# A convolution pipeline on eight cores: the matches of a tile are transposed by a DMA instead of by TensorE and ScalarE

## The chip, the cores and the metric

The kernel runs on the 8 cores of one Trainium2 chip. Each core takes one image of the batch and never talks to another. The time is the device time of the slowest core, in microseconds (us). A profiled execution also gives a trace of each core, and the rows below are from the slowest one, core 5.

## The reference

The input is x, (8, 32, 32, 256). Two blocks follow each other, each on a group-normalised x and added to it.

The first block is attention over overlapping 8x8 windows (stride 4, 8 heads). The second block is the one that the change touches. With `feat` the 1024 pixels of an image as 256-vectors, it computes

```python
norm = feat / jnp.maximum(jnp.linalg.norm(feat, axis=-1, keepdims=True), 1e-12)
A = jnp.einsum('bnc,cc,bcm->bnm', norm, W, jnp.swapaxes(norm, 1, 2))
A = A.reshape(b, n, t, nd)
top_A = jnp.argmax(A, axis=-1)
top_feat = local_feat[jnp.arange(b)[:, None, None], jnp.arange(t)[None, None, :], top_A]
```

so for each of 1024 pixels, and in each of the 32 image rows, the most similar of the row's 32 pixels is picked. Over the 32 picked vectors runs a depthwise convolution of 7 taps (26 outputs), then a layer norm over the 256 channels, a leaky ReLU, and the mean over the 26 outputs.

## The kernel before

Up to about 185 us of the trace a core does the attention block. Then comes the **table stage** (to about 232 us): 26 tables of 512 columns are built from the features and the convolution's taps, each as a float16 high part and a float16 low part (`table(n)`). Then comes the **group stage**, to the end.

The pixels are handled in 8 **tiles** of 128. A tile has 26 convolution outputs, taken two at a time, so 13 **pairs** (`pair(g)`, 104 in all), and two pairs make a **group** (52 groups, 6.5 for a tile). Per pair TensorE does four 128x512 matmuls of `ot` or `ot_mix` (the picks as 0/1 matrices) with the tables, into one of 5 PSUM banks. Per group, each engine does, in its own order of instructions:

- ScalarE (`group`, L1202): squares of both pairs (four 256-column pieces with a sum, L1199), the Prelu of the group two before (`z_ring`, 1024 columns, L1211), and a square root (L1214).
- VectorE (L1022): a reciprocal (L1026), then four 256-column pieces that scale and shift PSUM into `z_ring` (L1033). After that the PSUM banks are free, and a pair g of TensorE waits for the pieces of pair g - 5 (L727).
- GpSimd (`add`, L1279): adds most pairs into `acc`, three groups later. Two pairs a tile are summed by TensorE instead (`sum_up`, L736). At a tile's end `acc` is folded (L1291), VectorE takes the sum (`take_sum`, L1013), and GpSimd finishes the tile (L1298, L1301).

Beside this, the picks of a coming tile are found by the **near** stages. They are `sim0` and `sim1` (TensorE: six 128x512 matmuls each into banks 5 and 6, L383 to L385; VectorE: maximum per row, L992, and `eq`, a float16 0/1 matrix of 128x1024, L997); `turn` (TensorE: eight 128x128 transposes of `eq` into bank 5, L706; ScalarE: copy to `eq_t`, L1188); `count` (TensorE: two matmuls that count the earlier matches, into banks 5 and 6, L712; VectorE: keep the first match, `ot`, L1003); and `mix` (a rearranged copy `ot_mix`, on ScalarE for tiles 0 and 1, L1191, and on GpSimd for the others, L1275).

Where each near stage stands is written out by hand, in one list (`order`, from `conv_order`, L109) that all four engines follow:

```python
NEAR_STAGES = {"sim0": 0, "sim1": 1, "turn": 3, "count": 4, "mix": 6}
NEAR_FIRST = {7: (0, "sim0"), 9: (0, "sim1"), 11: (0, "turn"), 13: (0, "count"), 16: (0, "mix"), 19: (1, "sim0"), 22: (1, "sim1")}
NEAR_SECOND = {0: "turn", 2: "count", 4: "mix"}
def near_start(tile):
    return tile * PAIRS // 2 - NEAR_BEFORE
```

`NEAR_FIRST` puts a stage of tile 0 or 1 after a table, `NEAR_SECOND` one of tile 1 after a group. For tiles 2 to 7, with s = `near_start(tile)` = 4, 10, 17, 23, 30, 36, a stage is done after group s + its number. The distance from one s to the next is thus 6, 7, 6, 7, 6 groups. The first sim of a tile waits for `ot` of the tile before, as it reuses the bank of its count (L694).

The queue of SP issues DMAs in order: the moves of the first block, then for each tile a wait for its output and its store (L368 to L373).

Of the kernel before, what the change touches and what calls it, by code (L numbers as in the profile page):

```python
# [6 lines left out]
F16 = mybir.dt.float16  # L7
ALU = mybir.AluOpType
ACT = mybir.ActivationFunctionType
# [4 lines left out]
P = 128  # L14
PIX = ROWS * COLS
TILES = PIX // P
# [27 lines left out]
Y_BANKS, NEAR_BANK = 5, 5  # L44
# [6 lines left out]

TERMS = 32

NEAR_STAGES = {"sim0": 0, "sim1": 1, "turn": 3, "count": 4, "mix": 6}
NEAR_BEFORE = 9

NEAR_FIRST = {7: (0, "sim0"), 9: (0, "sim1"), 11: (0, "turn"), 13: (0, "count"), 16: (0, "mix"), 19: (1, "sim0"), 22: (1, "sim1")}
NEAR_SECOND = {0: "turn", 2: "count", 4: "mix"}
KEYS_AFTER = [3, 4, 5, 6]


# [81 lines left out]
def build(nc, d, out):  # L143
    ctx = ExitStack()
    with ctx:
# [62 lines left out]
        ident_h = sb("ident_h", [P, P], F16)  # L208
# [21 lines left out]
        eq = sb("eq", [P, ROWS, COLS], F16)  # L230
        eq_t = sb("eq_t", [P, TILES, P], F16)
# [27 lines left out]
        def col(i, n=1, p=P):  # L259
# [6 lines left out]
        ps = ctx.enter_context(nc.psum_tensor("ps", [P, 8, 512], F32))  # L266
# [7 lines left out]
            pv_ready attn_ready at_ready at_hi_ready at_lo_ready res_cleared moved_even moved_odd x2_ready  # L274
            ft_ready feat_act feat_dve nrm_ready nrm_inverse kn_ready knt_ready kn_hi_ready kn_lo_ready hi_ready lo_ready
            mk_ready m_ready mt_ready mt_copied f_mixed_ready g_ready table_ready g_summed f_hi_ready f_lo_ready
            a_ready a_eq et_ready et_copied count_ready ot_ready ot_mixed y_ready y_std y_rstd z_even z_odd l_ready l_added acc_folded l_summed sum_taken
            out_ready last_out_ready stored_even stored_odd dve_own act_own pool_own"""
        S = {n: sem(n) for n in names.split()}
        stored = [S["stored_even"], S["stored_odd"]]  # L280
# [43 lines left out]
        @block.sync  # L324
        def _(sp):
            def load(dst, src, signal):
                sp.dma_start(dst, src).then_inc(S[signal], 16)
            load(params[:], d["params"], "params_loaded")
            load(ident[:], d["ident"], "ident_loaded")
            for w in range(STRIDE):  # L330
                sp.dma_start(x_pix[w:P:STRIDE], d["x"][:, w:COLS:STRIDE]).then_inc(S["x_loaded"], 16)
            load(rel[:, 0:HD], d["rel"], "rows_loaded")
            load(rows[:, 0:2, :], d["rows"], "rows_loaded")
            load(group_avg[:], d["group_avg"], "sel_loaded")
            load(w_in, d["w_qkv"], "w_in_loaded")
            load(sel, d["sel"], "sel_loaded")
            load(sel_t[:], d["sel_t"], "consts_loaded")
            load(own_rows[:], d["own_rows"], "consts_loaded")
            load(earlier_in, d["earlier"], "consts_loaded")
            load(sides, d["sides"], "consts_loaded")  # L340
            load(b_out[:], d["b_out"], "consts_loaded")
            load(sign_at[:], d["sign_at"], "consts_loaded")
            load(bias_at[:], d["bias_at"], "consts_loaded")
            for a in range(HEADS // 2):
                at = a % 2 * 2 * HD
                load(w_out[a * HD:(a + 1) * HD], d["w_out"][at:at + 2 * HD, a // 2].rearrange("(r e) s n -> e r s n", r=2), "w_out_loaded")

            def stage(b):

                sp.dma_start(u_in[:, b % U_RING].rearrange("p h n -> p (h n)"),  # L350
                             x_tok[b * 16:b * 16 + 32].rearrange("p a h n -> p a (h n)")).then_inc(u_staged[b % U_RING], 16)

            def move(b):

                sp.wait_ge(S["pj_copied"], result_use(b) + 1)
                if b == 1:
                    sp.wait_ge(S["res_cleared"], 1)
                sp.dma_start((res_even if b % 2 == 0 else res_odd)[b * 16:b * 16 + 32], res_sb[:, b % 2, :]).then_inc(moved[b % 2], 16)
            sp.wait_ge(S["tok_ready"], 4)
            for b in range(U_RING):  # L360
                stage(b)
            for b in range(BANDS):
                if b + U_RING < BANDS:

                    sp.wait_ge(S["v_ready"], (b + 1) * NS)
                    stage(b + U_RING)
                move(b)
            for t in range(TILES):  # L368
                if t < TILES - 1:
                    sp.wait_ge(S["out_ready"], t + 1)  # L370
                else:
                    sp.wait_ge(S["last_out_ready"], 1)
                sp.dma_start(out[:, t * STRIDE:(t + 1) * STRIDE, :], out_sb[:, t % 2, :]).then_inc(stored[t % 2], 16)  # L373
            for u in range(2):
                sp.wait_ge(stored[u], TILES // 2 * 16)

        @block.tensor
        def _(pe):
            mm, tr = nc.tensor.matmul, nc.tensor.transpose
# [53 lines left out]
            for ci in range(CH):  # L433
                ins = tr(ps[0:TAPS, 4, ci * P:(ci + 1) * P], cv[:, ci, :], ident[:])
# [209 lines left out]
            for t in range(TILES):  # L644
                for ci in range(CH):
                    ins = mm(small[:, 16 + t * TAPS:16 + (t + 1) * TAPS], xn[:, ci, t * P:(t + 1) * P], cv_mean[:, ci, :],
                             start=(ci == 0), stop=(ci == CH - 1))
# [40 lines left out]
            def near(tile, stage):  # L688
                halves = [ps[:, NEAR_BANK + n, :] for n in range(2)]
                if stage in ("sim0", "sim1"):  # L690

                    n = int(stage == "sim1")
                    if tile:
                        pe.wait_ge(S["ot_ready"], 2 * tile - 1 + n)  # L694
                    else:
                        pe.wait_ge(S["lo_ready"], 2 + 2 * n)
                        pe.wait_ge(S["kn_lo_ready"], 2 + 2 * n)
                    at = slice(n * 512, n * 512 + 512)
                    for ci in range(CH):
                        q = slice(tile * P, (tile + 1) * P)  # L700
                        ins = three(halves[n], xn_hi[:, ci, q], xn_lo[:, ci, q], kn_hi[:, ci, at], kn_lo[:, ci, at], ci == 0, ci == CH - 1)
                    ins.then_inc(S["a_ready"], 1)
                elif stage == "turn":
                    pe.wait_ge(S["a_eq"], tile * 2 + 2)
                    for t in range(TILES):
                        ins = tr(halves[0].bitcast(F16)[:, t * P:(t + 1) * P], eq[:, 4 * t:4 * t + 4, :], ident_h[:])  # L706
                    ins.then_inc(S["et_ready"], 1)
                elif stage == "count":

                    pe.wait_ge(S["et_copied"], tile + 1)  # L710
                    for n in range(2):
                        mm(halves[n], earlier[:], eq_t[:, n * 4:n * 4 + 4, :], start=True, stop=True).then_inc(S["count_ready"], 1)  # L712

# [50 lines left out]
        def _(dve):  # L764
# [221 lines left out]
            def near(tile, stage):  # L986
                if stage in ("sim0", "sim1"):

                    n = int(stage == "sim1")
                    dve.wait_ge(S["a_ready"], tile * 2 + n + 1)  # L990
                    sim = ps[:, NEAR_BANK + n, :].rearrange("p (t j) -> p t j", j=COLS)
                    own(V.tensor_reduce(a_max[:, n], sim, AX.X, ALU.max))  # L992
                    at = slice(n * (ROWS // 2), (n + 1) * (ROWS // 2))
                    if tile:

                        dve.wait_ge(S["et_ready"], tile)
                    V.tensor_tensor(eq[:, at], sim, a_max[:, n].unsqueeze(2).broadcast_to([P, ROWS // 2, COLS]), ALU.is_equal).then_inc(S["a_eq"], 1)  # L997
                elif stage == "count":

                    for n in range(2):  # L1000
                        dve.wait_ge(S["count_ready"], tile * 2 + n + 1)
                        at = slice(n * 4, n * 4 + 4)
                        V.scalar_tensor_tensor(ot[:, tile % 2, at, :], ps[:, NEAR_BANK + n, :].rearrange("p (t n) -> p t n", n=P), 1.0, eq_t[:, at, :],  # L1003
                                               ALU.is_equal, ALU.mult).then_inc(S["ot_ready"], 1)
# [39 lines left out]
        def _(act):  # L1044
            A = nc.scalar.activation
# [137 lines left out]

            def near(tile, stage):
                u = tile % 2
                if stage == "turn":
                    act.wait_ge(S["et_ready"], tile + 1)
                    A(eq_t[:].rearrange("p t n -> p (t n)"), ps[:, NEAR_BANK, :].bitcast(F16), ACT.Copy).then_inc(S["et_copied"], 1)  # L1188
                elif stage == "mix" and tile < 2:
                    act.wait_ge(S["ot_ready"], tile * 2 + 2)  # L1190
                    A(ot_mix[0:64, u], ot[0:64, u, 2:2 + MIXED, :], ACT.Copy)  # L1191
                    A(ot_mix[64:P, u], ot[64:P, u, 0:MIXED, :], ACT.Copy).then_inc(S["ot_mixed"], 1)
# [190 lines left out]
```

## Time and profile before

| | |
|---|---|
| runs, median (lowest to highest) | 390.1 us (388.02 to 396.34) |
| the profiled execution | 388.46 us |
| its span on core 5, from first to last instruction | 386.7 us |
| spans of the other cores | 378.1 to 381.8 us |
| TensorE busy | 350.9 us, 91% |
| VectorE busy | 282.5 us, 73% |
| ScalarE busy | 270.7 us, 70% |
| GpSimd busy | 173.2 us, 45% |

Busy is the share of the span in which an engine has an instruction under way. The shares are means over stages with different limits. The matmuls are pipelined, so a row of TensorE overlaps the next, and the distance from start to start is what one costs. The same holds for the short rows of ScalarE.

### The profile page before, as it was taken

Reading aid. Unit: us, or ns where it says so; the run is one execution under the profiler, and the core shown is the slowest. Engines: PE = TensorE matmul, PEld = TensorE weight load, DVE = VectorE, ACT = ScalarE, POOL = GpSimd, SP = SyncE. Lnnn points to the kernel's source line nnn. Section 1 sums busy time; section 2 is a strip of 40 time slices with the busy share of each in tenths; the row PEclk is TensorE's granted clock in tenths of the full one; section 3 lists DMA queues with packets and bytes.
Section 4 is the critical chain, followed back from the end, with each engine's and each line's share of the span. In section 5 each row is a group of like instructions: output and inputs, shape, how many; then the busy total and the mean of one; then the engine's idle time right before and its main releaser. Section 6 shows DMA issues by size and latency. Waiting matters only on the chain.

```text
span 386.7 us, 7416 instructions; the slowest of 8 cores (378.1 to 386.7 us)
## 1 busy us (share of the span) xinstructions
PE 350.9 (91%) x2691; PEld 204.3 (53%) x2691; DVE 282.5 (73%) x646; ACT 270.7 (70%) x791; POOL 173.2 (45%) x164
## 2 busy tenths in 40 slices
PE   5699999999999998879899999989899989997955
PEld 5564467676766666679633334444444444443424
DVE  1786378776777775487648977879888979888773
ACT  1243397576757666311784639999999999999991
POOL 0470000000000000002799901578998999899984
PEclk9955599999999999999759999999999999999998
DMA  5330001022020101110000000000000000000000
GB/s 161 92 68 15 0 3 29 20 38 41 17 58 2 29 3 29 29 27 2 0 3 0 0 0 2 2 0 2 15 14 2 14 1 15 0 17 0 14 2 27
DMA packets 5682, 7.63 MB, mean 20 GB/s; under 512 B 1025, under 2 KB 3716, under 8 KB 5646
## 3 DMA queue, kind: packets, MB, share of 16 engines
q1 hardware_dynamic: 5646, 7.16, 7.8%
q8 instruction: 21, 0.34, 0.4%
q14 instruction: 15, 0.12, 0.1%
HBM read 2.44 MB, written 1.05 MB: 9 GB/s over the span
## 4 chain that ended last, share of the span: by engine, by line
PE 51%; ACT 31%; DVE 14%; issue 3%; DMA 1%; SPq 0%; DVEq 0%
ACT junk L1199 13%; ACT z_ring L1211 7%; PE ps L676 6%; PE ps L383 6%; PE ps L385 5%; PE ps L384 5%; PE ps L578 4%; DVE z_ring L1033 3%; PE ps L390 3%; PE ps L672 2%; PE ps L552 2%; PE ps L517 2%; PE ps L539 2%; ACT big L1084 2%; DVE x L921 2%
## 5 line engine op out<-in xcount | busy, mean ns | idle before, releaser
L1287 POOL TENSOR_TENSOR acc<-z_ring,acc 128x512 f32<-128x512 f32 x69 | 87.6, 1270 | 15.5 <-ACT z_ring L1211 8.5
L1033 DVE SCALAR_TENSOR_TENSOR z_ring<-ps,ssq,rows_bc 128x256 f32<-128x256 f32 x208 | 86.3, 478 | 1.8
L1199 ACT ACTIVATE junk<-ps 128x256 f16<-128x256 f32 x208 | 81.1, 468 | 0.8 <-PE ps L734 0.5
L1253 POOL TENSOR_TENSOR xn_lo<-xn,xn_hi 128x512 f16<-128x512 f32 x4 | 5.0, 1268 | 153.3 <-DVE xn_hi L939 153.3
L1211 ACT ACTIVATE z_ring<-z_ring 128x1024 f32<-128x1024 f32 x52 | 60.0, 1159 | 1.1 <-DVE z_ring L1033 1.1
L1199 ACT ACTIVATION_READ_ACCUMULATOR junk<-ps 128x1 f32 x208 | 58.3, 293 | 0.0
L731 PE MATMUL ps<-big,ot 128*128 128x512 f16 x104 | 39.5, 380 | 7.4 <-DVE z_ring L1033 7.4
L732 PE MATMUL ps<-big,ot 128*128 128x512 f16 x104 | 39.4, 379 | 0.0
L1084 ACT ACTIVATE big<-ps,own_rows 128x448 f16<-128x448 f32 x28 | 16.2, 630 | 25.6 <-PE ps L385 25.6
L871 DVE TENSOR_TENSOR big<-ps,big 128x256 f16<-128x256 f32 (+1 forms) x28 | 11.0, 392 | 25.7 <-ACT big L1110 25.7
L1270 POOL TENSOR_TENSOR z_ring<-w_taps,feat 128x512 f32<-128x512 f32 x20 | 26.6, 1357 | 2.8 <-DVE feat L958 2.8
L676 PE MATMUL ps<-z_ring,ident 128*128 128x512 f32 x40 | 25.7, 727 | 0.0
L1026 DVE RECIPROCAL ssq<-ssq 128x4 f32<-128x4 f32 x52 | 9.0, 174 | 22.5 <-ACT ssq L1214 22.5
L744 PE MATMUL ps<-z_ring,ident 128*128 128x256 f32 x76 | 20.6, 406 | 3.1 <-DVE total L1013 2.8
L731 PEld LDWEIGHTS ps<-big,ot 128*128 128x128 f16 x104 | 10.1, 97 | 25.1 <-DVE z_ring L1033 12.9
L383 PE MATMUL ps<-z_ring,w_hi 128*128 128x448 f16 x56 | 22.3, 399 | 0.9 <-ACT w_taps L1055 0.9
L1098 ACT ACTIVATE vals<-ps 64x256 f32<-64x256 f32 x49 | 18.6, 380 | 6.4 <-PE ps L385 6.0
L889 DVE SCALAR_TENSOR_TENSOR big<-ps,own_rows,big 128x448 f16<-128x448 f32 x28 | 17.8, 679 | 7.1 <-ACT big L1084 6.9
L384 PE MATMUL ps<-z_ring,w_hi 128*128 128x448 f16 x56 | 22.2, 397 | 0.0
L390 PE MATMUL ps<-ident 128*128 128x128 f32 x124 | 18.0, 312 | 4.6 <-DMA ident<-in_ident 4.6
L385 PE MATMUL ps<-z_ring,w_lo 128*128 128x448 f16 x56 | 22.1, 395 | 0.0
L1092 ACT ACTIVATE big<-big 128x512 f32<-128x512 f32 (+1 forms) x28 | 16.1, 576 | 7.7 <-DVE big L862 7.1
(210 smaller groups left out, 848.7 us busy)
## 6 DMA issues: line engine op xcount, KB each, us to landing
z_ring<-z_ring SPq DMA_DIRECT2D x7, 256.0 KB, 4.0
x_pix<-in_x SPq DMA_DIRECT2D x4, 256.0 KB, 4.7
res_even<-z_ring SPq DMA_DIRECT2D x4, 256.0 KB, 4.0
out<-out_sb SPq DMA_DIRECT2D x8, 128.0 KB, 2.1
feat<-in_w_qkv SPq DMA_DIRECT2D x1, 768.0 KB, 7.4
res_odd<-z_ring SPq DMA_DIRECT2D x3, 256.0 KB, 4.0
feat<-in_w_out SPq DMA_DIRECT2D x4, 64.0 KB, 3.1
group_avg<-in_group_avg SPq DMA_DIRECT2D x1, 128.0 KB
```

Of the source, the lines that this page charges most:

```text
L383: mm(o, a_hi, b_hi, start=first, stop=False)
L384: mm(o, a_hi, b_lo, start=False, stop=False)
L385: return mm(o, a_lo, b_hi, start=False, stop=last)
L390: mm(ps[:, PV_BANK, 0:P], ident[:], ident[:], start=True, stop=True)
L676: ins = mm(bank, ident[:], g_ring[:, n % GR, :], start=False, stop=True)
L731: mm(y, first, f_hi[:, a, 0, :], start=True, stop=False)
L732: mm(y, first, f_lo[:, a, 0, :], start=False, stop=False)
L1033: last = V.scalar_tensor_tensor(z_ring[:, slot, u, at], ps[:, pair_bank(2 * p + u), at], ssq[:, slot, 2, n:n + 1], rows_bc[:, 0, :], ALU.m ...
L1199: last = A(junk[:, g % 4 * 2 + o, :], ps[:, pair_bank(g), o * C:(o + 1) * C], ACT.Square, accum_out=ssq[:, g // 2 % ZR, 0, n:n + 1])
L1211: A(z, z, ACT.Prelu, alpha=NEG_SLOPE).then_inc(S["l_ready"], 1)
L1270: G.tensor_tensor(g, w_taps[:, 2 * pat:2 * pat + 2, :], src.unsqueeze(1).broadcast_to([P, 2, C]), ALU.mult).then_inc(S["g_ready"], 1)
L1287: G.tensor_tensor(acc[:, u, :], *terms, ALU.add).then_inc(S["l_added"], 1)
```

## The change

The transposes on TensorE (`turn`) and the copy on ScalarE go. In their place SP's queue issues one transposing DMA for a tile, from `eq` to `eq_t`, once both halves of `eq` are written and the picks of the tile before no longer need `eq_t`. TensorE's count waits for that DMA, and so does VectorE before it overwrites `eq` for the next tile. For tiles 2 to 7 `count` moves from group s + 4 to s + 5 and `mix` from s + 6 to s + 7; for tile 0 they move from after tables 13 and 16 to after 14 and 17; for tile 1 they stay after groups 2 and 4. On SP the DMA of tile t + 3 stands ahead of the store of tile t.

```diff
-NEAR_STAGES = {"sim0": 0, "sim1": 1, "turn": 3, "count": 4, "mix": 6}
+NEAR_STAGES = {"sim0": 0, "sim1": 1, "count": 5, "mix": 7}
-NEAR_FIRST = {7: (0, "sim0"), 9: (0, "sim1"), 11: (0, "turn"), 13: (0, "count"), 16: (0, "mix"), 19: (1, "sim0"), 22: (1, "sim1")}
-NEAR_SECOND = {0: "turn", 2: "count", 4: "mix"}
+NEAR_FIRST = {7: (0, "sim0"), 9: (0, "sim1"), 14: (0, "count"), 17: (0, "mix"), 19: (1, "sim0"), 22: (1, "sim1")}
+NEAR_SECOND = {2: "count", 4: "mix"}
...
+            def turn(tile):
+                sp.wait_ge(S["a_eq"], tile * 2 + 2)
+                if tile:
+                    sp.wait_ge(S["ot_ready"], tile * 2)
+                sp.dma_start_transpose(eq_t[:], eq[:].rearrange("p r c -> p (r c)")).then_inc(S["eq_turned"], 16)
+            for t in range(3):
+                turn(t)
             for t in range(TILES):
+                if t + 3 < TILES:
+                    turn(t + 3)
                 if t < TILES - 1:
                     sp.wait_ge(S["out_ready"], t + 1)
...
-                elif stage == "turn":
-                    pe.wait_ge(S["a_eq"], tile * 2 + 2)
-                    for t in range(TILES):
-                        ins = tr(halves[0].bitcast(F16)[:, t * P:(t + 1) * P], eq[:, 4 * t:4 * t + 4, :], ident_h[:])
-                    ins.then_inc(S["et_ready"], 1)
                 elif stage == "count":
-                    pe.wait_ge(S["et_copied"], tile + 1)
+                    pe.wait_ge(S["eq_turned"], (tile + 1) * 16)
...
                     if tile:
-                        dve.wait_ge(S["et_ready"], tile)
+                        dve.wait_ge(S["eq_turned"], tile * 16)
...
-                if stage == "turn":
-                    act.wait_ge(S["et_ready"], tile + 1)
-                    A(eq_t[:].rearrange("p t n -> p (t n)"), ps[:, NEAR_BANK, :].bitcast(F16), ACT.Copy).then_inc(S["et_copied"], 1)
-                elif stage == "mix" and tile < 2:
+                if stage == "mix" and tile < 2:
```

## Rows read from the trace of the kernel before

**Rows 1.** Busy time by stage: engines' us (instructions), TensorE clock, DMA share, GB/s.

```profile
200.00:230.00 30.00, 30.00 (x96) 10.57 (x95) 25.54 (x37) 15.87 (x26) 23.19 (x18) 0.97 0.00 0
290.00:320.00 30.00, 28.10 (x138) 13.41 (x139) 25.27 (x66) 29.80 (x111) 26.85 (x26) 1.00 0.02 5
```

**Rows 2.** Timeline of ScalarE, tile 4: start, us, engine, line, instruction [idle before <-releaser].

```profile
290.47 1.06 ACT L1211 ACTIVATE z_ring<-z_ring 128x1024 f32<-128x1024 f32 x1
291.60 1.02 ACT L1188 ACTIVATE eq_t<-ps 128x1024 f16<-128x1024 f16 x1
292.51 0.39 ACT L1199 ACTIVATE junk<-ps 128x256 f16<-128x256 f32 x1
...
295.07 0.42 ACT L1199 ACTIVATE junk<-ps 128x256 f16<-128x256 f32 x1
...
303.16 0.38 ACT L1199 ACTIVATE junk<-ps 128x256 f16<-128x256 f32 x1 [0.18 <-PE ps L734]
```

**Rows 3.** Timeline of TensorE around the same tile.

```profile
290.36 0.62 PE L706 MATMUL ps<-ident_h,eq 128*128 128x128 f16 x8 [0.66 <-DVE eq L997]
290.82 0.38 PE L731 MATMUL ps<-big,ot 128*128 128x512 f16 x1
...
293.41 0.59 PE L712 MATMUL ps<-eq_t,earlier 128*128 128x512 f16 x2
293.84 0.38 PE L731 MATMUL ps<-big,ot 128*128 128x512 f16 x1
...
297.77 0.39 PE L383 MATMUL ps<-kn_hi,xn_hi 128*128 128x512 f16 x1 [0.31 <-DVE ot L1003]
...
299.08 0.38 PE L731 MATMUL ps<-big,ot 128*128 128x512 f16 x1
...
302.75 0.38 PE L734 MATMUL ps<-big,ot_mix 128*128 128x512 f16 x1
```

**Rows 4.** Timeline of VectorE around the same tile.

```profile
289.62 0.69 DVE L997 TENSOR_TENSOR eq<-ps,a_max 128x512 f16<-128x512 f32 x1
...
295.46 1.66 DVE L1033 SCALAR_TENSOR_TENSOR z_ring<-ps,ssq,rows_bc 128x256 f32<-128x256 f32 x4
297.03 1.28 DVE L1003 SCALAR_TENSOR_TENSOR ot<-ps,eq_t 128x512 f16<-128x512 f32 x2
298.23 0.17 DVE L1026 RECIPROCAL ssq<-ssq 128x4 f32<-128x4 f32 x1
```

**Rows 5.** Timeline of VectorE and TensorE in the table stage, tile 0.

```profile
212.59 0.69 DVE L997 TENSOR_TENSOR eq<-ps,a_max 128x512 f16<-128x512 f32 x1
...
213.34 0.62 PE L706 MATMUL ps<-ident_h,eq 128*128 128x128 f16 x8
213.90 0.39 PE L672 MATMUL ps<-row_terms,mean_terms_t 32*128 32x512 f16 x1
...
216.55 0.59 PE L712 MATMUL ps<-eq_t,earlier 128*128 128x512 f16 x2
```

**Rows 6.** Tile 1: VectorE's last half of eq, and ScalarE's group 3.

```profile
230.53 0.69 DVE L997 TENSOR_TENSOR eq<-ps,a_max 128x512 f16<-128x512 f32 x1
...
240.62 0.40 ACT L1199 ACTIVATE junk<-ps 128x256 f16<-128x256 f32 x1
```

**Rows 7.** Timeline of GpSimd, 296.5 to 314.7 us: the only two rows with a wait.

```profile
297.69 1.26 POOL L1287 TENSOR_TENSOR acc<-z_ring 128x512 f32<-128x512 f32 x1 [0.52 <-ACT z_ring L1211]
...
311.98 2.68 POOL L1287 TENSOR_TENSOR acc<-z_ring,acc 128x512 f32<-128x512 f32 x2 [0.24 <-ACT z_ring L1211]
```

**Rows 8.** DMA issues (KB each, us to landing) and the hardware queue's packets.

```profile
z_ring<-z_ring SPq DMA_DIRECT2D x7, 256.0 KB, 4.0
out<-out_sb SPq DMA_DIRECT2D x8, 128.0 KB, 2.1
...
q1 hardware_dynamic: 5646, 7.16, 7.8%
```

**Rows 9.** One source line: the store's DMA instructions on SP's queue, ns.

```profile
L373 SPq DMA_DIRECT2D out<-out_sb x8: 538/539/568, 271.5 to 384.2; - x8
```

More of the change, by code:

```diff
@@ L276, in build @@
             mk_ready m_ready mt_ready mt_copied f_mixed_ready g_ready table_ready g_summed f_hi_ready f_lo_ready
-            a_ready a_eq et_ready et_copied count_ready ot_ready ot_mixed y_ready y_std y_rstd z_even z_odd l_ready l_added acc_folded l_summed sum_taken
+            a_ready a_eq eq_turned count_ready ot_ready ot_mixed y_ready y_std y_rstd z_even z_odd l_ready l_added acc_folded l_summed sum_taken
             out_ready last_out_ready stored_even stored_odd dve_own act_own pool_own"""
```

## The prediction, made before the change was run

> **What bounds the kernel now.** I read the busy time by stage first, then the timelines of single engines, because the whole-span shares (TensorE 91%, ScalarE 70%) hide the order of the limits. In the table stage TensorE is busy for all 30 us of a 30 us stretch. In the group stage ScalarE has 29.8 of 30 and TensorE 28.1 [rows 1]. The timeline of ScalarE shows what that means: its instructions follow each other without a gap. One group costs 2.56 us (292.51 to 295.07), and the copy of `eq_t` holds it for 0.91 us (291.60 to 292.51) [rows 2]. Three groups after 295.07 it should start at 302.75, and it starts at 303.16, on a product of TensorE: 0.41 us lost [rows 2].
>
> That product is late because of a chain. TensorE's first matmul of the next tile's `sim0`, at 297.77, waited for `ot` [rows 3], VectorE made `ot` at 297.03 straight after the scaling that began at 295.46 [rows 4], and from 297.77 TensorE works without a pause until the product is there. GpSimd is nearly full too. A tile takes 6.5 x 2.56 + 0.91 + about 0.5 = 18.0 us, and in it GpSimd waits only 0.52 + 0.24 us [rows 7]. TensorE's clock is at its upper level in this stretch (1.00, 2.4 GHz) [rows 1].
>
> **The change, part by part.** I write D for the time from the end of the last `eq` to the landed transpose.
>
> *The copy on ScalarE.* It goes for 7 tiles in the group stage (1 to 7): 7 x 0.91 = -6.4 us, on the engine that sets the pace. Tile 0's copy stands in the table stage, where TensorE sets the pace: 0.
>
> *The transposes on TensorE.* In tile 0 they hold it for 0.56 us (213.34 to 213.90) on the bound engine [rows 5]: -0.6 us. In the group stage they cost 0.46 us and a wait of 0.66 for `eq` [rows 3], in an engine with slack at that place: 0. If ScalarE ever caught up, that would be the reserve.
>
> *`count` one group later.* VectorE now makes `ot` after the scaling of group s + 5, not s + 4. `sim0` of the next tile waits for `ot`, and its place in the order has not moved. Now it starts 2.70 us after ScalarE's group s + 5 (295.07 to 297.77) [rows 2, 3]; then it starts 2.70 + 2.56 = 5.26 us after it. Where the next tile's s is 6 groups on, `sim0` stands right after group s + 6, and TensorE cannot do the pairs of s + 7 before it. `sim0` takes six matmuls (two take 0.43 us [rows 3]) = 1.3, and the pair to its readable product 1.06 (four matmuls from start to start but one, 0.65, and the last one's 0.38; 302.75 + 0.38 = 303.13 is when ScalarE goes on [rows 2, 3]). So the product is there at 5.26 + 2.36 = 7.62, and ScalarE wants it at 5.12. After the next sim the distance from `sim0` to the product of s + 8 is 303.16 - 297.77 = 5.39: it starts at 10.65 where a free ScalarE is at 7.68. So 2.97 us are lost where 0.41 are lost now: +2.56 us. The distances 4-10, 17-23 and 30-36 are of that kind: 3 x 2.56 = +7.7 us. Where it is 7 groups, `sim0` comes after the pairs of s + 7, as late relative to `ot` as it now is in the 6-group case: about 0.4 us lost, as now. Tile 1's stages keep their places: 0. VectorE's work for `ot` is the same, and so are the two counting matmuls.
>
> *`mix` one group later.* GpSimd's 1.7 us copy then follows the adds of group s + 4. The pairs that read it are in s + 9 or s + 10, and in the tight case (s + 9) the 2.5 us stall above comes before them. Cost 0; without that stall the cover would be a few tenths of a us, and it could cost up to those 1.7 us for three tiles.
>
> *SP's queue.* It is idle in these stages. The transpose of t + 3 becomes ready at about group s + 2, the store behind it at GpSimd's finish, and no store is the end of the chain except the last one, which has no transpose behind the seventh in front of it. 0.
>
> *The DMA, D.* No row has a transposing DMA. The nearest are the 128 KB store, 2.1 us, and 256 KB from SBUF to SBUF, 4.0 us [rows 8]. The matrix is 256 KB. I take 2.1 as the lower bound. For the upper bound, the queue's 5646 packets took 7.8% of 16 engines' 386.7 us, 85 ns each [rows 8]; a row of a 128x128 block has 256 bytes, so 1024 such pieces are 64 on an engine, 5.5 us, and with 2.1 us of landing 7.6 us. If blocks go singly it is more (second rival). I take D = 5.5, between 4.0 and 7.6.
>
> What D may be, tile by tile. With the copy gone ScalarE's group s + 6 starts at 291.60 + 2 x 2.56 = 296.72; the count (0.43) and a pair (1.06) must come before, so the DMA must land by 295.2. `eq` ends at 289.62 + 0.69 = 290.31 [rows 4]. So D up to 4.9 costs nothing; in tiles 2, 4 and 6 the stall after it absorbs 2.5 us more, so 7.4. In tiles 3, 5 and 7, whose own sims come late against ScalarE by some 0.9 us, it is 5.8. Tile 1: `eq` ends at 231.22, ScalarE's group 3 comes at 240.62 - 0.91 = 239.71 [rows 6], less 1.49: 7.0. Tile 0: `eq` ends at 213.28. TensorE reaches the count at 216.55 - 0.56 + one table (two took 213.90 to 216.55, so 1.33) = 217.3 [rows 5]. So 4.0, and each us more is a us of the bound engine. At D = 5.5 only tile 0 pays: +1.5 us.
>
> **Sum.** -6.4 - 0.6 + 7.7 + 1.5 = +2.2 us. The profiled execution took 388.46 us, 1.6 under the median of the runs, 390.1. Against that median: 392.3, say 392. For D from 2.1 to 7.3 the sum goes from +0.7 to 3 x 1.5 + 0.3 + 3.3 + 0.7 = +8.8, and a few us lie in the stall being smaller than I make it. This case's own range is 387 to 399.
>
> **Rivals.**
>
> *First: the later `ot` does not hold ScalarE, and the copy's time is gained.* For it: ScalarE is the fullest engine of the group stage [rows 1]. Against it: the wait of `sim0` for `ot` is there already [rows 3], and a group's delay is six times the 0.41 us that is lost. It would give up to -7.0 us. GpSimd limits that: 0.76 us of waits a tile [rows 7], over six tiles -4.6, and some more out of its six-deep ring. So about -5: 385.
>
> *Second: the transpose is slow, and TensorE waits for it in front of the count.* Behind that wait stand the pairs of group s + 6, then ScalarE. It decides from D of about 7.3. It comes out so if the eight 128x128 blocks are moved one after another: with only an issue of 0.54 us between them [rows 9] 8 x 0.54 + 2.1 = 6.4, with a whole landing each 8 x 2.1 = 16.8, middle about 10. At D = 10: tiles 3, 5, 7 cost 4.2 each, tiles 2, 4, 6 2.6 each, tile 1 3.0, tile 0 6.0, with the rest +0.7: +30, 420 us. At D = 8: 6.6 + 1.8 + 1.0 + 4.0 + 0.7 = +14, 404 us. For it: no row shows small pieces moving fast. Against it: 256 KB lands in 4.0 us. The Trainium skill speaks for this rival: its page VectorE: DVE Perf Modes, section The three transpose paths, gives a DMA transpose of one 128x128 block 1309 ns where TensorE takes 390 ns; eight blocks in a row would be an estimate of 10.5 us by that page. No row here shows a DMA transpose; TensorE's eight took 0.46 us from start to start [rows 3], so its part of that comparison is far from what this trace pays for one. The Trainium skill's page DMA: Bandwidth & Descriptors, section Latency and other measured facts, gives 261 GB/s for a transpose with a broken-up layout, by which 256 KB would be an estimate of 1 us plus the fixed part, and the sum +0.7.
>
> *Third: the change does not do what it says,* the copy or the transposes staying. The order's list leaves no place for them. 1%.
>
> **Chances and range.** Forecast 0.54, first rival 0.14, second 0.31, third 0.01. A measurement of this kernel tells about 2% (7.8 us) from no change. Faster by over 2% needs more than the first rival's whole gain: 0.03. Slower by over 2% is the second rival and a sliver of the forecast: 0.33. Within 2%: 0.64. The range for 8 in 10 takes in the first rival's 385 and the second up to D of 9 (+22, 412), and leaves out 1 to 2 in 10 beyond it: 384 to 412.
>
> **What would show it.** (1) ScalarE's rows of L1188 and TensorE's of L706 are gone, and one DMA a tile stands on SP; its time to landing is most of D. (2) In the timeline of TensorE the first L383 of tiles 3, 5 and 7 waits for `ot` by some 2.5 us and ScalarE idles as long behind it; in tiles 4 and 6 it hardly does. If those waits are absent, the first rival holds. (3) In front of L712 TensorE waits 1 to 2 us in tile 0 and little elsewhere; waits of several us in every tile mean the second rival. (4) `z_ring` additions of GpSimd wait longer than 0.8 us a tile. The forecast fails if D is over 7.3 us, or if TensorE gets the pairs of group s + 7 done in front of `sim0`.

## The result, and the profile after

The changed kernel takes 390.6 us (median of 20 runs, 387.38 to 391.75), the kernel before, timed beside it, 387.91 us (20 runs). Some executions of any kernel here fall in a slower state of the chip, and every ratio is formed from the others alone; it is therefore not quite the quotient of the two medians. The ratio is 1.0096, 95% interval 1.0068 to 1.0124: the change makes the kernel about 1% slower, 3.7 us. The forecast was 2.2 us more, 392 us, in a range of 384 to 412. The profiled execution has a span of 389.3 us, on core 6 (before: 386.7 us, on core 5).

The page of the changed kernel: span, busy time, the DMA queue, and then the issues with KB and us to landing. (The last line is from the list of DMAs. The lines L383, L712, L734, L997, L1003, L1199 and L1211 of the kernel before are now L394, L718, L740, L1003, L1009, L1202 and L1214.)

```profile
span 389.3 us, 7295 instructions; the slowest of 8 cores (380.9 to 389.3 us)
PE 345.9 (89%) x2627; PEld 200.5 (52%) x2627; DVE 281.5 (72%) x646; ACT 264.1 (68%) x783; POOL 173.0 (44%) x164
q1 hardware_dynamic: 14094, 9.26, 10.5%
eq_t<-eq SPq DMA_TRANSPOSE x8, 3.1
```

The work has gone where the change says. ScalarE has 8 instructions and 6.6 us less (270.7 to 264.1), TensorE 64 matmuls less. The DMA takes 8448 packets more (5646 in [rows 8]), and lands 3.1 us after its issue.

What came instead stands in the timeline of ScalarE (core 6, the waits for a product of TensorE in the group stage, but for one of 0.16 us at its start; the number in brackets is the wait).

```profile
264.37 0.38 ACT L1202 ACTIVATE junk<-ps 128x256 f16<-128x256 f32 x1 [4.03 <-PE ps L740]
267.39 0.38 ACT L1202 ACTIVATE junk<-ps 128x256 f16<-128x256 f32 x1 [0.19 <-PE ps L740]
285.95 0.38 ACT L1202 ACTIVATE junk<-ps 128x256 f16<-128x256 f32 x1 [0.18 <-PE ps L740]
301.49 0.38 ACT L1202 ACTIVATE junk<-ps 128x256 f16<-128x256 f32 x1 [2.34 <-PE ps L740]
304.51 0.38 ACT L1202 ACTIVATE junk<-ps 128x256 f16<-128x256 f32 x1 [0.19 <-PE ps L740]
323.06 0.39 ACT L1202 ACTIVATE junk<-ps 128x256 f16<-128x256 f32 x1 [0.18 <-PE ps L740]
338.60 0.38 ACT L1202 ACTIVATE junk<-ps 128x256 f16<-128x256 f32 x1 [2.34 <-PE ps L740]
341.62 0.38 ACT L1202 ACTIVATE junk<-ps 128x256 f16<-128x256 f32 x1 [0.19 <-PE ps L740]
```

Before, the longest of these waits on core 5 was 0.18 us [rows 2]. Now there are three long ones, at tiles 3, 5 and 7, and only 0.2 us at the tiles between. Behind each stands a wait of TensorE, and behind that one `ot`. The timelines of TensorE and VectorE around the second of them:

```profile
299.12 0.39 PE L394 MATMUL ps<-kn_hi,xn_hi 128*128 128x512 f16 x1 [2.44 <-DVE ot L1009]
...
296.80 1.66 DVE L1039 SCALAR_TENSOR_TENSOR z_ring<-ps,ssq,rows_bc 128x256 f32<-128x256 f32 x4
298.38 1.28 DVE L1009 SCALAR_TENSOR_TENSOR ot<-ps,eq_t 128x512 f16<-128x512 f32 x2
```

These are the rows of [rows 3, 4] again, with the wait of `sim0` grown from 0.31 to 2.44 us.

The first of the three stalls is 4.03 us, not 2.34. The timeline of TensorE there, and the busy time by stretches (columns as in [rows 1]), show why:

```profile
260.32 0.49 PE L394 MATMUL ps<-kn_hi,xn_hi 128*128 128x512 f16 x1 [2.86 <-DVE ot L1009]
260.60 0.63 PE L395 MATMUL ps<-kn_lo,xn_hi 128*128 128x512 f16 x1
261.02 0.63 PE L396 MATMUL ps<-kn_hi,xn_lo 128*128 128x512 f16 x1
...
250.00:260.00 10.00, 6.26 (x29) 2.83 (x26) 8.22 (x22) 10.00 (x40) 9.16 (x8) 1.00 0.14 26
260.00:270.00 10.00, 9.68 (x38) 4.25 (x38) 6.71 (x16) 5.74 (x22) 5.88 (x7) 0.83 0.00 0
```

After the wait the matmuls follow each other at 0.43 us and not at 0.22: the clock is at its lower level (1.2 GHz) up to about 263.6 us, and the stretch has a mean of 0.83. Over all 8 cores, 9 of the 24 long waits are followed by such a fall; before, no core had one between 220 and 350 us.

The length from the first to the last square of ScalarE says what the change did to the group stage, with the tail left out. The source line of core 1 (ns min/median/max, first and last start), of the kernel before and, in the second fence, of the changed one:

```profile
L1199 ACT ACTIVATE junk<-ps x208: 365/443/756, 227.3 to 368.9; 128x256 f16<-128x256 f32 x104
```

```profile
L1202 ACT ACTIVATE junk<-ps x208: 364/418/750, 226.0 to 369.7; 128x256 f16<-128x256 f32 x104
```

That is 141.6 us before and 143.7 after. The other cores fit a pattern, read from the same line of each. Before, all eight have 141.3 to 141.6. After, the two cores without a fall have 143.4 and 143.7, the three with one 144.9 to 145.2, the three with two 146.6 to 147.0. So the change costs 2.1 us in this stage on an undisturbed core, and each fall 1.5 to 1.8 more. The start of the group stage differs much more from core to core, by 8 to 10 us in both kernels, so the slowest core (6) is slow in part for reasons that are not the change's.

### The profile page after: what moved, and what is told of

Same layout as the page of the kernel before. It is cut to its first block, busy times and chain, and to the rows that moved or that the text cites. A ratio compares the mean times of both kernels' runs of the same rounds, so it can differ in the third digit from the quotient of the medians.

```text
span 389.3 us, 7295 instructions; the slowest of 8 cores (380.9 to 389.3 us)
## 1 busy us (share of the span) xinstructions
PE 345.9 (89%) x2627; PEld 200.5 (52%) x2627; DVE 281.5 (72%) x646; ACT 264.1 (68%) x783; POOL 173.0 (44%) x164
## 3 DMA queue, kind: packets, MB, share of 16 engines
q1 hardware_dynamic: 14094, 9.26, 10.5%
HBM read 2.44 MB, written 1.05 MB: 9 GB/s over the span
## 4 chain that ended last, share of the span: by engine, by line
PE 46%; ACT 33%; DVE 14%; issue 4%; POOL 3%; DMA 0%; POOLq 0%; DVEq 0%
ACT junk L1202 13%; ACT z_ring L1214 8%; PE ps L394 6%; PE ps L396 5%; PE ps L395 5%; PE ps L589 4%; PE ps L687 4%; POOL acc L1290 3%; DVE z_ring L1039 2%; PE ps L563 2%; PE ps L528 2%; PE ps L457 2%; PE ps L750 2%; PE ps L550 2%; ACT big L1090 2%
## 5 line engine op out<-in xcount | busy, mean ns | idle before, releaser
L1202 ACT ACTIVATE junk<-ps 128x256 f16<-128x256 f32 x208 | 80.5, 453 | 10.0 <-PE ps L740 9.8
L1214 ACT ACTIVATE z_ring<-z_ring 128x1024 f32<-128x1024 f32 x52 | 59.2, 1145 | 1.1 <-DVE z_ring L1039 1.1
L1202 ACT ACTIVATION_READ_ACCUMULATOR junk<-ps 128x1 f32 x208 | 55.4, 278 | 0.0
L737 PE MATMUL ps<-big,ot 128*128 128x512 f16 x104 | 39.9, 383 | 9.3 <-DVE z_ring L1039 8.5
L738 PE MATMUL ps<-big,ot 128*128 128x512 f16 x104 | 39.7, 381 | 0.0
L1273 POOL TENSOR_TENSOR z_ring<-w_taps,feat 128x512 f32<-128x512 f32 x20 | 25.2, 1288 | 2.8 <-DVE feat L964 2.8
L750 PE MATMUL ps<-z_ring,ident 128*128 128x256 f32 x76 | 21.7, 423 | 2.8 <-DVE total L1019 2.8
L687 PE MATMUL ps<-z_ring,ident 128*128 128x512 f32 x40 | 23.9, 680 | 0.0
L394 PE MATMUL ps<-z_ring,w_hi 128*128 128x448 f16 x56 | 22.3, 399 | 0.9 <-ACT w_taps L1061 0.9
L740 PE MATMUL ps<-big,ot 128*128 128x512 f16 x56 | 21.2, 379 | 0.0
```

The source lines that it names most:

```text
L394: mm(o, a_hi, b_hi, start=first, stop=False)
L687: ins = mm(bank, ident[:], g_ring[:, n % GR, :], start=False, stop=True)
L737: mm(y, first, f_hi[:, a, 0, :], start=True, stop=False)
L738: mm(y, first, f_lo[:, a, 0, :], start=False, stop=False)
L750: ins = mm(small[:, tile % 2 * C:(tile % 2 + 1) * C], ident[:], z_ring[:, g // 2 % ZR, g % 2, o * C:(o + 1) * C], start=(g == mine[0] and ...
L1202: last = A(junk[:, g % 4 * 2 + o, :], ps[:, pair_bank(g), o * C:(o + 1) * C], ACT.Square, accum_out=ssq[:, g // 2 % ZR, 0, n:n + 1])
```

## The experiments

Two theories stood against each other. **Theory 1**: the cost is the later count, by the wait of `sim0` for `ot`. **Theory 2**: it is the DMA, its latency or its traffic. All ratios are to the kernel before on the same chip, with the 95% interval.

**The order alone.** The kernel before, without a DMA:

```diff
-NEAR_STAGES = {"sim0": 0, "sim1": 1, "turn": 3, "count": 4, "mix": 6}
+NEAR_STAGES = {"sim0": 0, "sim1": 1, "turn": 3, "count": 5, "mix": 7}
```

and for tile 0 after tables 14 and 17.

> The kernel before, with its transposes on TensorE and its copy on ScalarE, but with count and mix one group later, as in the change. Theory 1 (the cost of the change is the first sim of tiles 3, 5 and 7 waiting for ot, which the move of count delays by a group): three stalls of ScalarE of 2.3 to 2.5 us each appear as in the changed kernel, with no gain against them, so 7 to 9 us slower than the kernel before, ratio 1.018 to 1.024. Theory 2 (the cost is the DMA, its latency or its traffic): no DMA here, so ratio 1.000 within 0.003.

Measured: 402.1 us, ratio 1.0358 (1.0288 to 1.0427), 13.9 us slower where 7 to 9 were expected. The timelines of ScalarE and, in the last line, of TensorE, core 7:

```profile
263.52 0.39 ACT L1199 ACTIVATE junk<-ps 128x256 f16<-128x256 f32 x1 [4.00 <-PE ps L734]
...
304.14 0.38 ACT L1199 ACTIVATE junk<-ps 128x256 f16<-128x256 f32 x1 [4.03 <-PE ps L734]
...
344.55 0.38 ACT L1199 ACTIVATE junk<-ps 128x256 f16<-128x256 f32 x1 [3.81 <-PE ps L734]
...
259.48 0.61 PE L383 MATMUL ps<-kn_hi,xn_hi 128*128 128x512 f16 x1 [2.93 <-DVE ot L1003]
```

The stalls come with the order and without any DMA, in the places of theory 1. Their sum is larger than expected, since here each of the three waits (2.93 us on TensorE, 2.4 to 2.9 in the changed kernel) is followed by a fall of the clock on this core: 11.8 us of stalls. Over all cores 22 of the 24 waits are followed by one, and the group stage is 152.7 to 154.5 us long, 12.7 us longer on the mean than before. Three later sims at the forecast 2.56 us make 7.7 of it, and 2.75 falls a core at 1.7 us another 4.7. Theory 2 is out as the cause of the loss.

**The DMA alone.** The changed kernel with its stages back:

```diff
-NEAR_STAGES = {"sim0": 0, "sim1": 1, "count": 5, "mix": 7}
+NEAR_STAGES = {"sim0": 0, "sim1": 1, "count": 4, "mix": 6}
```

and for tile 0 after tables 13 and 16.

> The changed kernel with count and mix at the places of the kernel before (4 and 6; after tables 13 and 16): the transpose by DMA alone. Theory 1: the stalls of 2.3 us are gone; the transpose takes about 3.5 us from eq to landing where TensorE and ScalarE can cover 2.4 in tiles 2, 4 and 6 and 3.3 in tiles 3, 5 and 7, so TensorE waits in front of the count, 3 x 1.1 + 3 x 0.2 us, and tile 0 pays 0.8; against 7.0 us of gain that is 2 to 3 us faster than before, ratio 0.993 to 0.996. Theory 2: the DMA's latency was hidden only by the later count, so it is slower than the changed kernel, ratio over 1.015.

Measured: 386.27 us, ratio 0.9943 (0.9895 to 0.9992). The timeline of TensorE, core 1, counts of tiles 2, 3 and 4:

```profile
253.72 0.60 PE L718 MATMUL ps<-eq_t,earlier 128*128 128x512 f16 x2 [0.23 <-DMA eq_t<-eq]
...
270.46 0.60 PE L718 MATMUL ps<-eq_t,earlier 128*128 128x512 f16 x2 [1.06 <-DMA eq_t<-eq]
...
289.82 0.60 PE L718 MATMUL ps<-eq_t,earlier 128*128 128x512 f16 x2 [0.23 <-DMA eq_t<-eq]
```

The size was right (0.23 and 1.1 us), but on the wrong tiles: the 1.1 us stand at tiles 3, 5 and 7. I had given those the longer cover, and they have the shorter one. From the end of `eq` to the moment when TensorE has nothing else to do before the count it is 2.1 us there and 2.95 at tiles 2, 4 and 6. The timeline of TensorE shows why: at tiles 2, 4 and 6 a sum over a pair (`sum_up`) stands directly ahead of the count, at 3, 5 and 7 it stands a group earlier.

```profile
288.56 1.03 PE L750 MATMUL ps<-z_ring,ident 128*128 128x256 f32 x4
```

The DMA alone is a gain.

**The traffic alone.** The kernel before, plus

```diff
+                sp.dma_start_transpose(eq_spare[:], eq[:].rearrange("p r c -> p (r c)")).then_inc(S["eq_turned"], 16)
```

for each tile, into a spare buffer.

> The kernel before, which keeps its transposes and its copy, plus the same eight transposing DMAs into a spare buffer that nothing reads; only VectorE's overwrite of eq waits for them too. Theory 1: the DMA's traffic costs nothing, ratio 1.000 within 0.003, and instructions of VectorE, ScalarE and GpSimd keep their lengths. Theory 2 (traffic of the 256-byte pieces slows the engines' access to SBUF): ratio 1.005 or more, with longer instructions beside the transfers.

Measured: 388.46 us, ratio 1.0003 (0.9956 to 1.0051). No cost is seen; the interval leaves room for up to 0.5%, wider than the 0.003 that I expected. The group stage leaves less room: it is 141.3 to 141.6 us long on the eight cores, as without these DMAs.

**The changed kernel again.**

> The changed kernel again, on the chip of the other three, to be compared with them. Both theories: ratio 1.007 to 1.012.

Measured: 390.45 us, ratio 1.0069 (1.0023 to 1.0114).

**The clock.** The changed kernel, with matmuls that nothing reads in most of the wait, into the bank of the next pair, which by then is free:

```diff
+                    if n == 0 and tile in (3, 5, 7):
+                        g = 2 * (near_start(tile) + 1)
+                        pe.wait_ge(S["z_even" if g % 2 else "z_odd"], (g - Y_BANKS) // 2 + 1)
+                        for _ in range(FILL):
+                            mm(ps[:, pair_bank(g), :], earlier[:], eq_t[:, 0:4, :], start=True, stop=True)
```

> The changed kernel, with nine matmuls of 128x512 that nothing reads (into the free bank of the pair that comes next) ahead of the first sim of tiles 3, 5 and 7, so that TensorE is busy for 1.9 of the 2.4 us in which it waits for ot. Theory A (in some of those waits TensorE's clock falls to its lower level, and that makes 4.0 us of a stall of 2.3): the granted clock stays 1.00 on all cores from 220 to 360 us, every one of the three stalls of ScalarE is 2.3 us, and the time is 1 to 3 us under the changed kernel's, ratio to the kernel before 1.000 to 1.004. Theory B (the clock has nothing to do with the wait): stalls of 4 us stay, ratio 1.007 to 1.010.

Measured: 387.74 us, ratio 1.0000 (0.9971 to 1.0029). The granted clock is 1.00 on all 8 cores in each 20 us stretch from 220 to 360 us. On core 7 the wait of TensorE is down to 0.92 us, and ScalarE waits as long as before, as it should; timelines of both:

```profile
258.13 0.39 PE L395 MATMUL ps<-kn_hi,xn_hi 128*128 128x512 f16 x1 [0.92 <-DVE ot L1016]
...
260.50 0.38 ACT L1209 ACTIVATE junk<-ps 128x256 f16<-128x256 f32 x1 [2.34 <-PE ps L747]
...
334.72 0.38 ACT L1209 ACTIVATE junk<-ps 128x256 f16<-128x256 f32 x1 [2.34 <-PE ps L747]
```

So useless matmuls make the kernel some 0.7 to 1% faster than the changed one, by ratios from different chips. That does not make the clock the whole loss: the group stage is 143.3 to 143.5 us long on all eight cores, what the two undisturbed cores of the changed kernel had, and 2.0 us longer than before. The ratio of 1.0000 (up to 1.0029) does not show these 2 us in full; why not was not tried.

**The wait of the sims taken away, the change's count kept.** Sims of tiles 3, 5 and 7 a group later:

```diff
-                     if p == near_start(tile) + n)
+                     if p == near_start(tile) + n + (tile % 2 == 1 and stage in ("sim0", "sim1")))
```

> The changed kernel, with both sims of tiles 3, 5 and 7 one group later, so that each tile's first sim stands two groups after the count before it. Theory 1: the three stalls of 2.3 us and the falls of the clock are gone; the transpose of those tiles now has a group less to land and TensorE waits for it by 0.2 to 1.1 us. 3 to 5 us faster than the kernel before, ratio 0.988 to 0.993. Rival (the distance between sim and count has no part in it): as the changed kernel, 1.007 to 1.010.

Measured: 384.56 us, ratio 0.9894 (0.9848 to 0.9939), as expected. The timeline of TensorE, core 2, first sim and count of tile 3:

```profile
262.32 0.39 PE L394 MATMUL ps<-kn_hi,xn_hi 128*128 128x512 f16 x1 [0.34 <-DVE ot L1009]
...
274.74 0.60 PE L718 MATMUL ps<-eq_t,earlier 128*128 128x512 f16 x2 [0.20 <-DMA eq_t<-eq]
```

Nothing but the place of six sims differs from the changed kernel, and its loss is gone. This is the experiment that shows the cause most directly.

**Two halves at the old places.**

```diff
+                for n in range(2):
+                    sp.wait_ge(S["a_eq"], tile * 2 + n + 1)
...
+                    sp.dma_start_transpose(eq_t[:, n * 4:n * 4 + 4, :], eq[:, n * 16:n * 16 + 16].rearrange("p r c -> p (r c)")).then_inc(S["eq_turned"], 16)
```

> Count and mix at the places of the kernel before, and the transpose in two DMAs, one for each half of eq as soon as that half is written. If the time to landing goes with the size, the second half lands about 1 us sooner than the whole, the waits of 1.1 us in front of the count in tiles 3, 5 and 7 fall under 0.3 us, and the time is 1 to 3 us under the run with the whole transpose at the old places: ratio 0.987 to 0.992. If it is a fixed time, the ratio stays at 0.994.

> The kernel with the transpose in two DMAs and count and mix at the places of the kernel before, again, for a firmer ratio: 0.981 to 0.988.

Measured: 382.71 us, ratio 0.9842 (0.9786 to 0.9899), and the second time 381.13 us, 0.9882 (0.9827 to 0.9937). The DMAs, and the count of tile 3 on core 0 in the first of the two:

```profile
eq_t<-eq SPq DMA_TRANSPOSE x16, 2.5
...
269.93 0.60 PE L719 MATMUL ps<-eq_t,earlier 128*128 128x512 f16 x2 [0.42 <-DMA eq_t<-eq]
```

A half lands in 2.5 us, the whole in 3.1: 0.6 us less, not 1. The waits of 1.1 us fell to 0.42, not under 0.3. The time is at the better end of what was expected, or just past it, and both versions beat both kernels.

**Both sims together, count at 4.**

```diff
-NEAR_STAGES = {"sim0": 0, "sim1": 1, "count": 5, "mix": 7}
+NEAR_STAGES = {"sim0": 0, "sim1": 0, "count": 4, "mix": 6}
```

> The changed kernel with both sims of a tile after the same group, and count and mix at 4 and 6 of it: three groups and a half for the transpose, and ot a group sooner. Theory 1: no wait of the sims for ot beyond 0.3 us and none for the transpose, but TensorE does 2.6 us of sims in a row, so ScalarE waits 1 to 1.3 us at tiles 3, 5 and 7. 3 to 5 us faster than the kernel before, ratio 0.987 to 0.993.

Measured: 385.35 us, ratio 0.9949 (0.9903 to 0.9995), less than I expected. Timeline of ScalarE, core 5:

```profile
261.03 0.38 ACT L1202 ACTIVATE junk<-ps 128x256 f16<-128x256 f32 x1 [1.05 <-PE ps L740]
280.31 0.38 ACT L1202 ACTIVATE junk<-ps 128x256 f16<-128x256 f32 x1 [0.91 <-PE ps L740]
...
316.48 0.38 ACT L1202 ACTIVATE junk<-ps 128x256 f16<-128x256 f32 x1 [0.91 <-PE ps L740]
333.36 0.38 ACT L1202 ACTIVATE junk<-ps 128x256 f16<-128x256 f32 x1 [1.04 <-PE ps L740]
```

The waits have the expected 1 us, but they stand at every tile, also where seven groups lie between two starts.

**Two halves at the change's places.** The same two DMAs, with count at 5.

> The changed kernel, with count and mix where the change put them, and the transpose in two DMAs. Theory 1 (the gain of the two halves comes only from an earlier count; at the later places the transpose is hidden in either form and the first sims still wait for ot): as the changed kernel, ratio 1.006 to 1.011, with the three stalls of 2.3 us or more. Rival (two smaller DMAs are cheaper by themselves): under 1.002.

Measured: 390.07 us, ratio 1.0061 (1.0019 to 1.0102). Core 2's timeline of ScalarE has the stalls of the changed kernel, to the hundredth:

```profile
264.35 0.38 ACT L1203 ACTIVATE junk<-ps 128x256 f16<-128x256 f32 x1 [4.03 <-PE ps L741]
...
301.44 0.38 ACT L1203 ACTIVATE junk<-ps 128x256 f16<-128x256 f32 x1 [2.34 <-PE ps L741]
...
338.53 0.38 ACT L1203 ACTIVATE junk<-ps 128x256 f16<-128x256 f32 x1 [2.34 <-PE ps L741]
```

So the form of the DMA does nothing by itself. It is worth something only because it lets the count stand earlier.

**Two halves, change's count, odd tiles' sims later.**

> Two DMAs, count and mix where the change put them, and the sims of tiles 3, 5 and 7 one group later. Theory 1: no wait for the transpose is left (it was 0.2 us in three tiles with the whole one) and the waits of 0.34 us for ot stay, so within 1 us of the kernel with the whole transpose and these sims: ratio 0.986 to 0.991, and 1 to 2 us behind the halves at the old places.

Measured: 381.91 us, ratio 0.9864 (0.9796 to 0.9932). It cannot be told from the halves at the old places (0.9842 and 0.9882), and the 1 to 2 us that I expected it to be behind them are not there: its group stage is 136.8 to 137.1 us long, theirs 136.9 to 137.7.

**The group stage in all runs.** The length from the first to the last square of ScalarE, over the eight cores of each profiled execution, separates the runs more sharply than the whole time does:

| kernel | length, us | falls of the clock, of 24 |
|---|---|---|
| before | 141.3 to 141.6 | 0 |
| before, extra DMAs | 141.3 to 141.6 | 0 |
| before, order alone | 152.7 to 154.5 | 22 |
| changed | 143.4 to 147.0 | 9 |
| changed, again | 143.3 to 146.7 | 4 |
| changed, two halves | 143.3 to 145.2 | 5 |
| changed, matmuls in the wait | 143.3 to 143.5 | 0 |
| changed, sims of 3, 5, 7 later | 138.0 to 138.2 | 0 |
| whole DMA, old places | 140.0 to 140.5 | 0 |
| sims together, count at 4 | 139.7 to 140.2 | 0 |
| two halves, old places | 136.9 to 137.6, 137.0 to 137.7 | 0 |
| two halves, sims later | 136.8 to 137.1 | 0 |

For the kernels without a long wait the last column says that the mean clock of every core is 1.00 from 235 to 350 us.

## Why the prediction came out as it did

The time, 390.6 us, lies in the range, and the forecast's side (a little slower, within 2%) was right. The sum of +2.2 us, against 3.7 measured, was near in part by luck: one term was too large, and a cost was missing.

- *The copy on ScalarE, -6.4 us, and TensorE's transposes of tile 0, -0.6 us.* The rows are gone. That the gain is real is shown by the versions without the stalls: -4.1 us with the sims moved (0.9894), -4.6 to -6.1 with two halves. It is 0.4 us smaller than forecast. For tiles 2 to 7 the distance from Prelu to Prelu falls from 3.47 to 2.57 us where the copy stood, 0.90 each. For tile 1 only 0.5 us is gained, as ScalarE comes to wait for TensorE there; timelines of ScalarE, core 1, before (first square at 227.27) and after (first square at 226.00), so 6.08 us and 5.57 to the first Prelu:

```profile
229.22 1.01 ACT L1188 ACTIVATE eq_t<-ps 128x1024 f16<-128x1024 f16 x1
...
233.35 1.07 ACT L1211 ACTIVATE z_ring<-z_ring 128x1024 f32<-128x1024 f32 x1
```

```profile
228.19 0.39 ACT L1202 ACTIVATE junk<-ps 128x256 f16<-128x256 f32 x1 [0.16 <-PE ps L740]
...
231.57 1.07 ACT L1214 ACTIVATE z_ring<-z_ring 128x1024 f32<-128x1024 f32 x1
```

- *`count` later, +7.7 us.* Right in mechanism, tiles and size. On core 1 the distance from Prelu to Prelu at the second stall is 2.67 us before (293.00 to 295.67) and 5.23 after (291.25 to 296.48), so +2.56, to the hundredth; at the other two it is +2.59 and +2.56. Where the distance is seven groups, another 0.13 us is lost each time, which I had at nothing. The prediction's two terms of the group stage give 7.7 - 6.4 = +1.3 us; with the smaller gain and these losses it is 7.7 + 0.3 - 5.9 = +2.1, and the cores with no fall of the clock measure +2.1. The order alone shows the same stalls without the DMA, and moving six sims removes them.
- *The DMA, D = 5.5 us, +1.5 us in tile 0.* This is the term that was mis-sized. `eq` of tile 0 ends at 211.63 us and TensorE's weights for the count are loaded at 215.09, so D is 3.5, between my lower bound of 2.1 and the plain copy's 4.0. I had moved up from 4.0 for 1024 pieces at the mean time of a packet, 85 ns [rows 8]. That price was the wrong step: the 8448 packets more raise the queue's share of 16 engines' span from 7.8% to 10.5%, which is about 20 ns for each of them (an estimate from the two pages of the profile). The rows below show a wait of 0.24 us there, and that tile 0's cover was 3.2 us and not 4.0:

```profile
210.94 0.69 DVE L1003 TENSOR_TENSOR eq<-ps,a_max 128x512 f16<-128x512 f32 x1
211.66 1.32 SPq L374 DMA_TRANSPOSE eq_t<-eq  x1
215.09 0.10 PEld L718 LDWEIGHTS ps<-eq_t,earlier 128*128 128x128 f16 x1 [0.24 <-DMA eq_t<-eq]
```

- *What was missing: TensorE's clock.* I priced TensorE's wait as time alone. Where a fall follows it, the stall is 4.0 us and not 2.3, so up to 1.7 us more. The slowest core of the profiled execution, 6, has one such fall: its group stage is 145.2 us, that of the slowest core before 141.4, so 3.8 more, which is the 2.1 of the stage and 1.7 for the fall. With D right, tile 0 would have cost 0.2 us and not 1.5, and the sum would have been about +0.9. So the term for D, 1.3 us too large, happened to cover most of what one fall costs. With every size as measured, and the -0.6 us of the transposes as forecast, it is 2.1 + 0.2 - 0.6 + 1.7 = +3.4, close to the 3.7.
- *The cover by tile.* I gave tiles 3, 5 and 7 more of it than 2, 4 and 6 (5.8 against 4.9 us). The run with the DMA at the old places shows the opposite, 1.1 against 0.23 us of wait. I had reasoned from late sims and left out TensorE's own sum ahead of the count. It cost nothing in the sum, as D stayed under both.
- *The first rival* (no stall) is refuted by the three stalls. *The second* (a slow transpose) is refuted by 3.1 us to landing. The Trainium skill's page VectorE: DVE Perf Modes, section The three transpose paths, with 1309 ns for a 128x128 block, gave an estimate of 10.5 us for eight in a row; the trace disagrees with using it so, 3.1 us for all eight blocks. The Trainium skill's page DMA: Bandwidth & Descriptors, section Latency and other measured facts, with 261 GB/s, is near: from half to whole it is 128 KB in 0.6 us, about 218 GB/s.

## What to carry to other kernels

A stage that is moved later to hide a transfer is also late for whoever waits for it: look for that one first, and count the distance to it in the units of the loop, here two groups in a cycle that has six or seven. The same transfer gained 4 to 6 us as soon as the next tile's first sim stood two groups behind the count, or the transfer was issued in halves so that the count did not have to move. A wait on TensorE costs more than its length where its clock falls behind it, so such a wait is worth filling or splitting.

## What the runs showed of the hardware that I had not expected

- A transposing DMA of a 128x1024 float16 matrix, from SBUF to SBUF, holds SP's queue for 1.25 us (0.54 for a plain store [rows 9]) and lands 3.1 us after its issue, sooner than a plain copy of the same 256 KB from SBUF to SBUF in this kernel (4.0 us); half of it lands in 2.5 us. The line of the issue, core 6 of the changed kernel (ns min/median/max):

```profile
L374 SPq DMA_TRANSPOSE eq_t<-eq x8: 1233/1250/1530, 211.7 to 345.0; - x8
```

- The same wait of TensorE, 2.4 to 2.9 us, is followed by 1.2 GHz for some 3 us in some cases and by nothing in others: 9 of 24 in the changed kernel, 4 of 24 when it was run again, 5 of 24 with two halves at the same places. In these three together it is 8 of 24 after the first waits (2.8 to 2.9 us) and 10 of 48 after the others (2.4 to 2.5 us). In the order alone, where the waits are 2.93 us, it is 22 of 24. With the wait cut to 0.5 to 0.9 us by matmuls that nothing reads it was 0 of 24. What decides between the cases with the longer wait was not tried.
